# A decoder's attentions: four instead of twelve row pieces of the next unit ahead of the first scores

## The chip, the cores and the metric

The kernel runs on one core of a Trainium2 chip. The metric is the device time of one execution in microseconds, of which the shown runs give a median. A core has five engines with queues of their own: TensorE (PE, matrix products, with its weight loads shown as PEld), VectorE (DVE), ScalarE (ACT), GpSimd (POOL) and SyncE (SP), which here issues most of the DMAs. They wait for each other by semaphores, and each works off its instructions in the order written.

## The reference

The program is a decoder of two layers over 2 x 512 tokens of 256 values, with a context of 2 x 1024 rows. Each step is added to its input and normalised over the row:

```python
x = layernorm(x + retention(x))
x = layernorm(x + cross_attention(x, ctx))     # 16 heads, 512 queries, 1024 keys
x = layernorm(x + mixture_of_experts(x))       # 2 of 8 experts, and a shared one
x = layernorm(x + self_attention(x))           # 16 heads, 512 queries and keys
x = layernorm(x + gather_attention(x, ctx))    # keys: the best context row of each token
x = layernorm(x + fp4_mlp(x))
```

Three of these steps are softmax attentions over 2 x 16 heads of 16 values:

```python
scores = einsum('bhqd,bhkd->bhqk', Q, K) / sqrt(16)
out = einsum('bhqk,bhkd->bhqd', softmax(scores), V)
```

The softmax is computed with the maximum of each row of scores taken off.

## The kernel before

The three attentions share one function per engine, `attention(i, keys, ...)`: i = 0 with 1024 keys, 1 and 2 with 512. The 32 heads (both batches) go in eight units of four heads; the code calls a unit a quad. Scores are needed in two forms. A *row piece* (L539) is a matmul that has 128 queries of a head on the partitions and 512 keys along the row; from two of them, a *double* of 1024 columns, VectorE takes the negated row maxima in one reduce (L1044). A *score* (L551) is a matmul that has 128 keys on the partitions and the head's 512 queries along the row. The maxima, split into three bf16 parts, stand as three further rows in the query stack, so that a score comes out with its maximum taken off already. ScalarE takes the exponential (L1462), and a *value round* (L562) multiplies four heads' exponentials with the values, one round per 128 keys, in eight PE matmul records.

A unit has `steps` scores and as many row pieces: 32 in attention 0, and 16 in attentions 1 and 2. Banks set the order: the row pieces have room for two doubles (`row_double`), so the first piece of a double waits for the reduce of the double two before it (`row_free`); the scores have three banks, freed by ScalarE's exponentials.

The maxima of a unit go a longer way. When its last double is reduced, VectorE transposes them and makes the parts in five small steps (L1051 to L1059). SyncE writes them to DRAM (L1839) and, once they have landed, issues three reads into the query stack (L1842). TensorE waits for these (`negm_in`) ahead of the unit's first score. So the row pieces run ahead of the scores by a unit and a *lead*: while unit u is scored, TensorE issues the row pieces of unit u + 1 and the first ones of unit u + 2. TensorE's order is written out: first `steps + LEAD` row pieces, with LEAD = 12, then for each unit the wait and for each score m the score, in every fourth step a value round, and one row piece:

```python
for quad in range(QUADS):
    pe.wait_ge(sm[f"negm_in{quad % 2}"], 48 * (quad // 2 + 1))
    for m in range(steps):
        score_piece(quad, m)
        ...
        row_piece((quad + 1) * steps + LEAD + m)
```

A value round stands behind every fourth score, first behind score 6 (counted from 0); its place is between that score and the row piece of that step. VectorE's order is the maxima of unit 0, then `second_half`, then the maxima of unit 1 and so on. `second_half` does something in attention 1 alone: there VectorE scales and splits the queries and keys of the second batch into bf16 parts (L852 to L861) between the maxima of the first two units.

Of the kernel before, what the change touches and what calls it, by code (L numbers as in the profile page):

```python
# [55 lines left out]
QH = 4  # L56
QUADS = U // QH
LEAD = 12
Q_PARTS = (0, 0, 1, 1, 0, 2)
K_PARTS = (0, 1, 0, 1, 2, 0)  # L60
SLOTS = len(Q_PARTS)
EXTRA = SLOTS * HD
# [18 lines left out]
def wait(eng, sem, count):  # L81

    if not isinstance(count, int) or count > 0:
        eng.wait_ge(sem, count)
# [12 lines left out]
def decoder(nc, a, out):  # L97
    with ExitStack() as ctx:
# [207 lines left out]
        def _(pe):  # L306
# [85 lines left out]
            def stacks(g, round_, shared_keys=False):  # L392

                pe.wait_ge(q_staged[g], round_ * STAGED)
                if not shared_keys:
                    pe.wait_ge(k_staged[g], round_ * STAGED)
                elif g % DC == 0:
                    pe.wait_ge(k_staged[g // DC], round_ * STAGED)
                if round_ > 1 and g % DC == 0:
                    pe.wait_ge(rows_loaded[g // DC], ROWS_LOADED[round_ - 2])  # L400
# [111 lines left out]
            def attention(i, keys, ahead, second_half=lambda: None):  # L512

                sm = att_sems[i]
                pieces, shared = keys // P, i == 2
                steps = QH * pieces
                row_rows = KROWS if i == 0 else EXTRA

                def keys_at(u, at, n):

                    first = u // H * keys + at if shared else u * keys + at
                    return slice(first, first + n)

                def row_piece(r):

                    quad, m = divmod(r, steps)
                    if r >= QUADS * steps:
                        return
                    if r % (2 * steps) == 0:
                        stacks(r // (2 * steps), i + 2, shared)  # L530
                    double, half = divmod(r, 2)
                    if half == 0:
                        wait(pe, sm["row_free"], double - 1)
                    if keys == S2:
                        (h, t), at = divmod(m // 2, TJ), half * 512
                    else:
                        (h, t), at = divmod(m, TJ), 0
                    u = quad * QH + h
                    last = pe.matmul(row_double[double % 2][:, half * 512:(half + 1) * 512],  # L539
                                     qstack[0:row_rows, u * T + t * P:u * T + (t + 1) * P],  # L540
                                     kstack[0:row_rows, keys_at(u, at, 512)], start=True, stop=True)
                    if half:
                        last.then_inc(sm["row_full"], 1)

                def score_piece(quad, m):

                    n = quad * steps + m
                    wait(pe, sm["probs_ready"], n - NS + 1)
                    k, h = divmod(m, QH)
                    u = quad * QH + h  # L550
                    pe.matmul(act_bank[n % NS][:, :], kstack[0:KROWS - 1, keys_at(u, k * P, P)],  # L551
                              qstack[0:KROWS - 1, u * T:(u + 1) * T], start=True, stop=True).then_inc(sm["score_full"], 1)

                def value_round(quad, k):

                    if k == 0:
                        wait(pe, sm["out_moved"], quad)
                        pe.wait_ge(sm["values_placed"], quad + 1)
                    pe.wait_ge(sm["probs_ready"], quad * steps + QH * (k + 1))
                    for h in range(QH):  # L560
                        at = (h * pieces + k) * VW
                        last = pe.matmul(out_bank[h * VW:(h + 1) * VW, :], quad_values[quad % 2][:, at:at + VW],  # L562
                                         weights[(quad * steps + k * QH + h) % 8], start=(k == 0), stop=(k == pieces - 1))
                    last.then_inc(sm["pv_done"], 1)

                pe.wait_ge(dve_free, dr.n)
                for r in range(steps + LEAD):
                    if r == 4:
                        second_half()
                        pe.wait_ge(act_free, ar.n)  # L570
                    row_piece(r)
                for quad in range(QUADS):
                    pe.wait_ge(sm[f"negm_in{quad % 2}"], 48 * (quad // 2 + 1))
                    for m in range(steps):
                        score_piece(quad, m)
                        if m % QH == 2:
                            if m > 2:
                                value_round(quad, m // QH - 1)
                            elif quad:
                                value_round(quad - 1, pieces - 1)  # L580
                        row_piece((quad + 1) * steps + LEAD + m)
                        if quad == QUADS - 1 and m % (steps // TJ) == 1:
                            if m == 1:
                                pe.wait_ge(sm["row_free"], QUADS * steps // 2)
                            ahead(m // (steps // TJ))
                value_round(QUADS - 1, pieces - 1)
                pe.wait_ge(sm["out_moved"], QUADS)
# [10 lines left out]
            def project(i, t):  # L598
# [3 lines left out]
                mark["projected", i] = dr.n  # L602

            attention(0, S2, lambda t: project(0, t))


# [121 lines left out]

            transpose_by_dim(0)
            attention(1, T, transpose_heads, lambda: transpose_by_dim(1))  # L730

            transpose_x(3, TJ)
# [26 lines left out]
            for b in range(B):  # L759
                pe.wait_ge(gathered, 16 * TT)  # L760
                def emit(bank):
# [3 lines left out]
                    return last  # L765
                to_dve(emit)
            attention(2, T, lambda t: project(2, t))
            for t in range(TJ, TT):
                project(2, t)
# [609 lines left out]
        def _(act):  # L1379
# [160 lines left out]
            act.wait_ge(rest_ready, RESTS_BEFORE + 2)  # L1540
            for s, i in enumerate(Q_PARTS):
                if i == 2:
# [240 lines left out]
        def _(sp):  # L1783
# [24 lines left out]
            def stage(stack, part, keys, slots, staged, g):  # L1808

                b, c = divmod(g, DC)  # L1810
                for s, i in enumerate(slots):
                    sp.dma_start(
                        stack[s:EXTRA:SLOTS, g * UC * keys:(g + 1) * UC * keys].rearrange("d (h n) -> d h n", h=UC),
                        part[i][:, (c * B + b) * keys:(c * B + b + 1) * keys]).then_inc(staged[g], 16)
# [5 lines left out]
            def stage_queries(g, count):  # L1820
                sp.wait_ge(qparts_ready, count)
                stage(qstack, qparts, T, Q_PARTS, q_staged, g)

# [283 lines left out]
```

## Time and profile before

| what | before |
|---|---|
| median of 3 runs | 1032.23 us (1030.43 to 1032.44) |
| profiled execution, time | 1031.82 us |
| profiled execution, span | 1030.0 us |
| TensorE busy | 887.3 us, 86% |
| VectorE busy | 694.7 us, 67% |
| ScalarE busy | 433.2 us, 42% |
| GpSimd busy | 161.6 us, 16% |
| mean granted TensorE clock | 0.909 of full speed |

The span is the time from the first to the last instruction of the profiled execution; its own time is 1.8 us longer. All times in the rows are microseconds from the start of the span, unless they are a duration. A row of the timeline gives start, duration, engine, line, operation, what is written from what is read, and how many such instructions follow each other; in brackets stands the idle time of the engine before it and what ended that. The duration of a matmul contains its way through the array, so matmuls that follow each other overlap, and the distance of their starts tells more.

### The profile page before, as it was taken

To read this page: it belongs to the slowest core of one execution; us is meant where nothing else is said; L and a number is where in the kernel's file an instruction comes from. 1 tells how busy PE (TensorE), PEld (TensorE's weight loads), DVE (VectorE), ACT (ScalarE), POOL (GpSimd) and SP (SyncE) were. 2 spreads that over 40 slices of the span, in tenths; PEclk is the share of its full clock that TensorE was granted. 3 is DMA by queue.
4 is the path that set the end of the run, shared out by engine and by line. 5 is a ranking of instruction groups with operands and counts; after the bars stand their busy time and mean duration, and the time that the engine had idled before them with its cause. 6 is when DMAs were issued, how large, how long until landed. Compare 5 with 4: busy or idle time off the path is not lost. (4 is left out here: it accounts for less than half of the span.)

```text
span 1030.0 us, 12035 instructions
## 1 busy us (share of the span) xinstructions
PE 887.3 (86%) x4054; PEld 403.7 (39%) x4054; DVE 694.7 (67%) x1142; ACT 433.2 (42%) x833; POOL 161.6 (16%) x194
## 2 busy tenths in 40 slices
PE   6988988899999988998999935999786799976896
PEld 2565653122222225555666611222232122234563
DVE  4667877788888626315661389887377788747965
ACT  0200321388888981222222321777522177752222
POOL 2200122000000000662111141000114000011211
PEclk9986998599999998999999955999898599988998
DMA  8780077300003249212111352212322000110001
GB/s 280 195 270 7 13 162 155 60 2 7 14 14 115 75 160 349 85 24 67 47 42 36 106 123 63 70 26 68 98 71 58 9 10 26 26 38 1 1 0 41
DMA packets 76885, 77.56 MB, mean 75 GB/s; under 512 B 26806, under 2 KB 62216, under 8 KB 76424
## 3 DMA queue, kind: packets, MB, share of 16 engines
q1 hardware_dynamic: 73324, 70.78, 24.5%
q0 software_dynamic: 2640, 5.26, 1.6%
q10 hardware_dynamic: 864, 0.79, 0.3%
q8 instruction: 33, 0.54, 0.2%
q14 instruction: 24, 0.20, 0.1%
HBM read 40.11 MB, written 10.19 MB: 49 GB/s over the span
## 5 line engine op out<-in xcount | busy, mean ns | idle before, releaser
L1044 DVE TENSOR_REDUCE negmax<-row_banks 128x1 f32<-128x1024 f32 (+1 forms) x256 | 300.9, 1215 | 64.3 <-PE row_banks L539 64.2
L539 PE MATMUL row_banks<-arena 100*128 100x512 bf16 (+1 forms) x512 | 210.2, 432 | 49.7 <-DVE negmax L1044 28.8
L551 PE MATMUL act_bank<-arena 99*128 99x512 bf16 x512 | 193.1, 391 | 7.0 <-DMA arena<-max_scr 3.6
L539 PEld LDWEIGHTS row_banks<-arena 100*128 100x128 bf16 (+1 forms) x512 | 48.0, 101 | 220.3 <-DVE negmax L1044 156.6
L325 PE MATMUL row_banks<-arena,parts 128*128 (+1 forms) x324 | 92.3, 425 | 0.5 <-ACT parts L1415 0.5
L1462 ACT ACTIVATE pool<-act_bank 128x512 f32<-128x512 f32 x128 | 70.8, 598 | 51.5 <-PE act_bank L551 51.3
L1462 ACT ACTIVATE pool<-act_bank,maskbias 128x512 f32<-128x512 f32 x128 | 81.3, 688 | 17.1 <-PE act_bank L551 17.0
L1462 ACT ACTIVATE xT<-act_bank,maskbias 128x512 f32<-128x512 f32 x128 | 80.7, 690 | 10.4 <-PE act_bank L551 9.8
L551 PEld LDWEIGHTS act_bank<-arena 99*128 99x128 bf16 x512 | 49.1, 99 | 83.3 <-ACT pool L1462 25.7
L1462 ACT ACTIVATE xT<-act_bank 128x512 f32<-128x512 f32 x128 | 70.2, 606 | 17.6 <-PE act_bank L551 17.5
L562 PE MATMUL out_bank<-xT,arena 128*32 128x512 f32 x512 | 68.2, 605 | 2.2 <-ACT xT L1462 2.2
L562 PE MATMUL out_bank<-pool,arena 128*32 128x512 f32 x512 | 69.5, 615 | 0.3
L325 PEld LDWEIGHTS row_banks<-arena,parts 128*128 128x128 f32 x324 | 54.5, 191 | 16.3 <-issue 12.0
L325 PE MATMUL row_banks<-xT,wmat 128*128 128x512 f32 x96 | 47.5, 654 | 11.8 <-DMA wmat<-in_ret_qk 8.9
L1248 DVE TENSOR_TENSOR pool<-row_banks,pool 128x512 f32<-128x512 f32 x23 | 15.9, 691 | 59.5 <-PE row_banks L325 59.5
L1628 POOL COPY arena<-arena 128x256 f32<-128x256 f32 (+1 forms) x24 | 11.7, 494 | 250.4 <-PE out_bank L562 245.6
L325 PE MATMUL act_bank<-arena,parts 128*128 x92 | 43.4, 594 | 1.1 <-ACT parts L1489 1.1
L900 DVE TENSOR_TENSOR x<-row_banks,x 128x256 f32<-128x256 f32 x48 | 19.9, 414 | 35.6 <-PE row_banks L325 25.2
L1494 ACT ACTIVATE pool<-act_bank 128x512 f32<-128x512 f32 x23 | 13.7, 597 | 69.0 <-PE act_bank L325 69.0
L1676 POOL TENSOR_TENSOR parts<-pool,parts 128x512 bf16<-128x512 f32 (+1 forms) x22 | 25.5, 1161 | 102.3 <-DVE parts L861 102.3
L1422 ACT COPY arena<-act_bank 128x256 f32<-128x256 f32 x16 | 6.0, 372 | 79.0 <-PE act_bank L325 79.0
L1734 POOL DMA_INDIRECT y_scr<-pool,targets x23 | 23.1, 1006 | 98.3 <-DVE pool L1253 90.0
(217 smaller groups left out, 1205.2 us busy)
## 6 DMA issues: line engine op xcount, KB each, us to landing
arena<-parts SPq DMA_DIRECT2D x138, 128.0 KB, 2.4
arena<-in_w SPq DMA_DIRECT2D x26, 512.0 KB, 6.4
arena<-parts SPq DMA_DIRECT2D x24, 256.0 KB, 7.6
arena<-wmat SPq DMA_DIRECT2D x28, 128.0 KB
xs_scr<-in_zeros SPq DMA_DIRECT2D x1, 2944.0 KB, 12.7
parts<-xs_scr SPq DMA_DIRECT2D x23, 128.0 KB, 2.0
arena<-in_table SPq DMA_DIRECT2D x4, 512.0 KB, 7.8
arena<-in_ctxT SPq DMA_DIRECT2D x1, 2048.0 KB, 13.3
```

What stands on the lines that cost most here:

```text
L325: last = pe.matmul(dst, l, r, start=(i == 0), stop=(i == len(pairs) - 1))
L539: last = pe.matmul(row_double[double % 2][:, half * 512:(half + 1) * 512], qstack[0:row_rows, u * T + t * P:u * T + (t + 1) * P], kstack[0 ...
L551: pe.matmul(act_bank[n % NS][:, :], kstack[0:KROWS - 1, keys_at(u, k * P, P)], qstack[0:KROWS - 1, u * T:(u + 1) * T], start=True, stop=Tr ...
L562: last = pe.matmul(out_bank[h * VW:(h + 1) * VW, :], quad_values[quad % 2][:, at:at + VW], weights[(quad * steps + k * QH + h) % 8], start ...
L900: emptied(dve.tensor_tensor(xt_(t), bank()[:, 0:D], xt_(t), ALU.add))
L1044: dve.tensor_reduce(negmax[:, d * columns:(d + 1) * columns], row_double[n % 2].rearrange("p (c n) -> p c n", c=columns), X_AXIS, ALU.max, ...
L1248: emptied(dve.tensor_tensor(hs[j % 2], bank()[:, :], hs[j % 2], ALU.mult))
L1462: act.activation(weights[n % 8], act_bank[n % NS][:, :], ACT.Exp, bias=maskbias[:, at:at + 1] if i == 0 else 0.0).then_inc(sm["probs_ready ...
L1494: emptied(act.activation(hs[j % 2], bank()[:, :], ACT.Silu))
L1628: pool.tensor_copy(quad_values[quad % 2].rearrange("p (x two) -> p x two", two=2)[:, 0:each, 0], values[:, quad * each:(quad + 1) * each]) ...
L1676: pool.tensor_tensor(p[2][0:n, cols], ring[thirds[0] % len(ring)][0:n, :], p[1][0:n, cols], ALU.subtract).then_inc(ready, 1)
L1734: pool.indirect_dma_start(y_scr[:, :], bass.IndirectOffsetOnAxis(ap=targets[:, j:j + 1], axis=0), ys[j % YS_RING], None).then_inc(ys_store ...
```

## The change

The row pieces ahead of the first score are `steps + 4` instead of `steps + 12`. The missing lead is built up inside unit 0: behind the n-th score, row pieces are issued up to `steps + 4 + n * 3 // 2`, that is one and two by turns, and never beyond `steps + 12 + n`, which was the count before. The two counts meet at n = 16. In attentions 1 and 2 this is the end of unit 0, in attention 0 its middle. From there on the order is the one before.

```diff
+FIRST_LEAD = 4
...
-                for r in range(steps + LEAD):
+                for r in range(steps + FIRST_LEAD):
                     if r == 4:
                         second_half()
                         pe.wait_ge(act_free, ar.n)
                     row_piece(r)
+                issued = steps + FIRST_LEAD
                 for quad in range(QUADS):
                     pe.wait_ge(sm[f"negm_in{quad % 2}"], 48 * (quad // 2 + 1))
                     for m in range(steps):
...
-                        row_piece((quad + 1) * steps + LEAD + m)
+                        n = quad * steps + m + 1
+                        due = min(n + steps + LEAD, steps + FIRST_LEAD + n * 3 // 2)
+                        while issued < due:
+                            row_piece(issued)
+                            issued += 1
```

## Rows read from the trace of the kernel before

**Rows 1.** The page's costliest groups of instructions: the maxima.
```profile
L1044 DVE TENSOR_REDUCE negmax<-row_banks 128x1 f32<-128x1024 f32 (+1 forms) x256 | 300.9, 1215 | 64.3 <-PE row_banks L539 64.2
```

**Rows 2.** Timeline, a group of four scores in attention 2: start us, us, what.
```profile
828.21 1.07 PE L562 MATMUL out_bank<-xT,arena 128*32 128x512 f32 x8
...
829.21 0.39 PE L539 MATMUL row_banks<-arena 96*128 96x512 bf16 x1
...
830.07 2.35 DVE L1044 TENSOR_REDUCE negmax<-row_banks 128x2 f32<-128x1024 f32 x2 [0.49 <-PE row_banks L539]
...
830.75 0.38 PE L551 MATMUL act_bank<-arena 99*128 99x512 bf16 x1
...
831.06 1.06 PE L562 MATMUL out_bank<-pool,arena 128*32 128x512 f32 x8
```

**Rows 3.** Chain of waits, units 1 to 5 of attention 2: start us, us, what.
```profile
839.31 0.39 PE row_banks L539
...
888.03 0.39 PE row_banks L539
```

**Rows 4.** Timeline of the start of attention 0.
```profile
183.90 0.21 DVE L1051 STREAM_TRANSPOSE negmax_t<-negmax 128x32 f32<-128x32 f32 x1
...
185.02 0.35 SPq L1839 DMA_DIRECT2D max_scr<-negparts  x1
...
189.96 1.88 SPq L1842 DMA_DIRECT2D arena<-max_scr  x3
...
193.30 0.61 PE L551 MATMUL act_bank<-arena 99*128 99x512 bf16 x1 [2.60 <-DMA arena<-max_scr]
```

**Rows 5.** Timeline of attention 1, its start and unit 1's first score.
```profile
627.32 1.88 SPq L1842 DMA_DIRECT2D arena<-max_scr  x3
...
634.58 7.05 DVE L1044 TENSOR_REDUCE negmax<-row_banks 128x2 f32<-128x1024 f32 x6
...
635.85 2.17 PE L539 MATMUL row_banks<-arena 96*128 96x512 bf16 x4 [10.11 <-DVE negmax L1044]
...
640.16 0.63 PE L551 MATMUL act_bank<-arena 99*128 99x512 bf16 x1
...
652.85 0.38 PE L551 MATMUL act_bank<-arena 99*128 99x512 bf16 x1
```

**Rows 6.** Timeline of attention 2, its start and unit 1's first score.
```profile
813.69 0.34 SPq L1839 DMA_DIRECT2D max_scr<-negparts  x1
...
815.18 1.84 SPq L1842 DMA_DIRECT2D arena<-max_scr  x3
...
819.17 0.63 PE L551 MATMUL act_bank<-arena 99*128 99x512 bf16 x1
...
832.72 0.38 PE L551 MATMUL act_bank<-arena 99*128 99x512 bf16 x1
```

**Rows 7.** Stretches: us, busy us of each engine, then TensorE's granted clock (PEclk).
```profile
core 0: us, PE busy (x) PEld busy (x) DVE busy (x) ACT busy (x) POOL busy (x), PEclk, DMA share, GB/s
193.30:207.46 14.16, 14.15 (x57) 3.82 (x58) 8.38 (x7) 10.52 (x17) 0.00 (x0) 0.72 0.00 0
640.16:652.85 12.69, 12.69 (x58) 3.80 (x56) 10.71 (x14) 8.24 (x16) 0.00 (x0) 0.81 0.10 22
812.50:818.70 6.20, 4.50 (x9) 0.66 (x10) 6.03 (x11) 0.00 (x0) 0.00 (x0) 0.50 0.04 6
819.17:832.72 13.55, 13.55 (x57) 3.72 (x56) 10.71 (x14) 9.30 (x17) 0.00 (x0) 0.75 0.03 4
```

**Rows 8.** Timeline of attention 0's first scores, up to the 17th.
```profile
198.15 0.63 PE L539 MATMUL row_banks<-arena 100*128 100x512 bf16 x1
...
198.58 0.63 PE L551 MATMUL act_bank<-arena 99*128 99x512 bf16 x1
...
201.01 0.48 PE L539 MATMUL row_banks<-arena 100*128 100x512 bf16 x1
...
207.46 0.38 PE L551 MATMUL act_bank<-arena 99*128 99x512 bf16 x1
```

## The prediction

> **What bounds the kernel now.** I read the page's costliest groups first: the maxima (L1044), 1.2 us per double of row pieces, lead the list [rows 1]. Next I read the timeline of a settled attention [rows 2]. From one value round (L562) to the next, with four row pieces (L539) and four scores (L551), it is 831.06 - 828.21 = 2.85 us. Matmuls start 0.22 us apart (829.21 to 830.75 in seven steps), so eight take 1.76 and the value round holds TensorE for the other 1.09. VectorE needs 2.35 us for its two reduces in that time. So TensorE bounds the settled attention and VectorE is close behind. The chain of waits shows that every later unit of the last attention takes the same time [rows 3]: (888.03 - 839.31) / 4 = 12.18 us, against 4 x 2.85 = 11.40 of groups. A delay at the start of unit 1 isn't worked off; it stays to the end of its attention, and what follows hangs on the attention's last outputs. So I add the delays of the three attentions.
>
> Then I read the start of each attention in the timeline. In attention 0 the maxima of unit 0 leave at 185.02, the three reads that put them into the query stack are issued from 189.96 on, and the first score waits until 193.30; the lead was done 2.60 before [rows 4]. In attention 1 VectorE splits the other half's operands between the maxima of units 0 and 1: its reduces go on at 634.58, TensorE gets its next row piece at 635.85 after 10.11 us of standing, and the first score comes at 640.16 [rows 5]. In attention 2 the reads are issued at 815.18 and the first score comes at 819.17 [rows 6]. Last I read the granted clock by stretches [rows 7]. Ahead of the third first score it is 0.50, that is 1.2 GHz; from the first score to the one that I compare below its mean is 0.72, 0.81 and 0.75. Between the levels 0.5 and 1 these means put the rise to 2.4 GHz 7.9, 4.8 and 6.8 us behind the first score (14.16 x 2 x 0.28, and so on).
>
> **The change, part by part.** Instructions, DMAs and waits stay the same in kind and number; only TensorE's order changes, and no queue is passed. Eight row pieces per attention move from ahead of the wait for the maxima to between the first sixteen scores, by turns one and two. From the sixteenth score on both orders have the same lead, so I compare the time of the score behind it: the 17th in attention 0, the first of unit 1 in the others. Before, it is 207.46 [rows 8], 652.85 [rows 5] and 832.72 [rows 6].
>
> *What is removed* is the lead's time ahead of the first score. In attention 0 it lies under the wait for the reads, which stay where they are: gain 0. There a score came 3.34 us after the issue of the first read (189.96 to 193.30), so in attention 2 it can come at about 815.18 + 3.4 = 818.6 instead of 819.17: gain 0.6. In attention 1 the same sum gives 627.32 + 3.4 = 630.7, and score 0 runs 9.5 us earlier. But row piece 20 stands behind it. That needs a bank whose reduce is VectorE's first after the split, so TensorE stands again until 635.85 [rows 5], and score 1 comes after it.
>
> *What is added* is counted in starts of matmuls, 0.427 us apart at 1.2 GHz (198.15 to 198.58 [rows 8]). With nine row pieces among them, score 6 starts 15 x 0.427 = 6.40 us after score 0: 199.70 in attention 0, 825.0 in attention 2. In attention 1, with score 0 done, it is 14 x 0.427 after 635.85: 641.83. ScalarE doesn't hold this up, as the extra row pieces leave it more time per score than before. Then comes a value round: from score 6 to the row piece behind it 2.43 us at 1.2 GHz (198.58 to 201.01 [rows 8]), and 0.31 + 1.00 = 1.31 at 2.4 GHz [rows 2].
>
> From here the work is at 2.4 GHz, and **VectorE is the bound**. A group of four scores now has six row pieces, three doubles. TensorE alone needs 10 x 0.22 + 1.09 = 3.3 us, three reduces need 3 x 1.175 = 3.53 (7.05 for six [rows 5]). And the two don't fit into each other: the sixth row piece waits for the second of these reduces, the value round stands behind it, and the next double behind that. So a group takes 0.41 (row piece to reduce: the double's second piece starts 2 x 0.22 behind 829.21, the reduce at 830.07 [rows 2]) + 2 x 1.175 + 0.09 (reduce to row piece, 635.76 to 635.85 [rows 5]) + 0.22 (to the score) + 0.31 + 1.00 = 4.38 us instead of 2.85. Two such groups and four starts of 0.22 make 9.64 from the row piece behind the first value round to the compared score. In attentions 1 and 2 the small steps that close the maxima of unit 1 fall into this too. They hold VectorE for about 1.0 us (183.90 to the hand-over at 185.02 [rows 4]), mostly while the value round runs; working it through leaves 0.17: 9.8.
>
> When the clock rises in the new stream no row shows. I take the mean of the three, 6.5 us, from the start of the unbroken stream (635.85 in attention 1). That puts the first value round nearly wholly at 2.4 GHz, at 1.35 to 1.4. Attention 0: 199.70 + 1.35 + 9.64 = 210.7, 3.2 later than 207.46. Attention 1: 641.83 + 1.4 + 9.8 = 653.0, 0.2 later. Attention 2: 825.0 + 1.35 + 9.8 = 836.2, 3.4 later. Sum: **+6.8 us**. Lower end: with the rise after 4.8 us only 11 starts are at 1.2 GHz, the other three or four take 0.22 and some 0.3 of waits for reduces. That gives 210.2, 652.6 and 835.6, together +5.4. Upper end: value round still at 1.2 GHz, 2.43 in each, together +10.0.
>
> The maxima of unit 1 come later too. From their last reduce it is 1.1 us to the hand-over and 4.9 to the landing (813.69 to 818.6), and the first score of unit 1 comes 9.8 - 0.41 - 2.35 = 7.0 behind that reduce. One microsecond of slack is left, so I cost this at nothing; a read that takes longer is a wait by as much.
>
> **The rivals.** *Absorbed.* If the eight moved row pieces cost TensorE's time alone, at 2.4 GHz and with no wait for reduces, they cost 8 x 0.22 = 1.8 in attention 0 and 1.2 in attention 2. Attention 1 then gains what VectorE allows: eight reduces from 634.58 end at 644.0, the compared score comes 7.0 later, 1.9 early. Sum +1.1: 1032.9. Against it: the clock is low for most of the first sixteen scores [rows 7], and three reduces need 3.53. 10%.
>
> *Later clock.* In attention 0 TensorE would idle from 185 on until 193.30; in attention 2 from about 813.5, where it is now busy for 4.50 of 6.20 us [rows 7]. If the rise comes one group later, a value round and a group run at 1.2 GHz: 1.1 + (10 x 0.427 + 2.0 - 4.38) = 3.0 us more for a stage, 1041.6 for one, 1047.6 for all. Against it: in the third stage the clock is at 1.2 GHz already before the change, and the new stream has no gaps. 10%. The Trainium skill (TensorE: Matmul & The Clock Gate, "HAM oscillation — how this bites in real kernels") holds that a long enough idle gap sends TensorE back to the low clock, so that the next burst starts slow; by it the shorter lead speaks against the change, and the trace agrees in so far as the bursts behind the present waits start slow.
>
> *Faster.* If the scores of attention 1 could run on from 630.7 while VectorE splits, its stage would move by the whole 9.5 us, and the sum would be 3.2 + 3.4 - 9.5 = -2.9: 1028.9. It decides at row piece 20: only if that needn't wait for VectorE. For it speaks that TensorE is idle there for 10 us; against it that those 10.11 us are a wait for this very reduce [rows 5], and the order is score 0, row piece 20, score 1. 6%, with what I may have overlooked.
>
> **How the numbers follow.** The sum is made against the profiled execution, 1030.0 of span and 1031.8 of time; the median of the runs is 1032.2, 0.4 above. 1031.8 + 6.8 = 1038.6, with a range of its own of 1037.2 to 1041.8. The forecast has 74%, absorbed 10, later clock 10, faster 6. Absorbed is no change, within 0.2% or 2.1 us, about what a measurement of this kernel can tell: 10%. Slower 84%, faster 6%. The range takes in the absorbed case and one late clock: 1033 to 1042.
>
> **What the profile would show.** Right: the first score of attention 0 still some 3.3 us behind the first read's issue, and no earlier; in attention 1 a lone score about 9 us ahead of the others' present start, then a wait of some 4.5 us for a reduce; in each first unit, once the clock is up, value rounds about 4.4 us apart and row pieces waiting for reduces; in the units after it 12.18 us as before. Wrong: value rounds below 3.5 us apart there (VectorE isn't the bound), a compared score that isn't some 3 us late in attentions 0 and 2, or a delay that is gone some units later.

## The result, and the profile after

| | before | after |
|---|---|---|
| median of 4 runs each | 1032.34 us (1030.43 to 1033.21) | 1041.45 us (1039.62 to 1043.37) |
| ratio, 95% interval | | 1.0088 (1.0067 to 1.0109) |
| profiled execution, time and span | 1031.82, 1030.0 us | 1039.62, 1037.8 us |
| TensorE busy | 887.3 us | 882.5 us |
| VectorE busy | 694.7 us | 693.7 us |
| mean granted TensorE clock | 0.909 | 0.912 |

The change makes the kernel slower by 9.1 us (0.0088 x 1032.3, interval 6.9 to 11.3). 6.8 were forecast, 1038.6 us with a range of 1033 to 1042. The engines have no more to do than before, TensorE even 4.8 us less, mainly as its 512 row pieces take 422 ns in the mean instead of 432. So the lost time is waiting.

The page's costliest groups, after (busy us and mean ns, then idle us just before and what ended them):

```profile
L1050 DVE TENSOR_REDUCE negmax<-row_banks 128x1 f32<-128x1024 f32 (+1 forms) x256 | 300.3, 1215 | 72.2 <-PE row_banks L540 71.9
L540 PE MATMUL row_banks<-arena 100*128 100x512 bf16 (+1 forms) x512 | 204.7, 422 | 47.5 <-DVE negmax L1050 26.6
```

Against [rows 1] the maxima cost the same, and VectorE stands 7.9 us longer ahead of them (64.3 to 72.2), nearly all of it for row pieces. The first unit of attention 0 in the timeline of after shows why:

```profile
186.12 0.35 SPq L1845 DMA_DIRECT2D max_scr<-negparts  x1
191.40 1.88 SPq L1848 DMA_DIRECT2D arena<-max_scr  x3
194.63 0.61 PE L552 MATMUL act_bank<-arena 99*128 99x512 bf16 x1 [8.59 <-DMA arena<-max_scr]
...
200.94 1.07 PE L563 MATMUL out_bank<-pool,arena 128*32 128x512 f32 x8
201.94 0.39 PE L540 MATMUL row_banks<-arena 100*128 100x512 bf16 x1
202.36 3.49 DVE L1050 TENSOR_REDUCE negmax<-row_banks 128x1 f32<-128x1024 f32 x3 [0.89 <-PE row_banks L540]
203.64 0.39 PE L540 MATMUL row_banks<-arena 100*128 100x512 bf16 x1 [0.45 <-DVE negmax L1050]
204.78 0.39 PE L540 MATMUL row_banks<-arena 100*128 100x512 bf16 x1 [0.31 <-DVE negmax L1050]
205.31 1.07 PE L563 MATMUL out_bank<-xT,arena 128*32 128x512 f32 x8
209.69 1.06 PE L563 MATMUL out_bank<-pool,arena 128*32 128x512 f32 x8
...
211.57 0.38 PE L552 MATMUL act_bank<-arena 99*128 99x512 bf16 x1
```

TensorE now stands 8.59 us for the maxima where it stood 2.60 [rows 4], and the first score comes no earlier: 3.23 us behind the first read's issue, before 3.34. The row pieces taken out from under that wait come back between the scores. There both engines wait in turn: the row piece of 203.64 for a reduce (0.45), that of 204.78 for the next (0.31), and VectorE 0.89 for the row piece that stands behind the value round. VectorE's three reduces, 3.49 us, and this wait fill the group. The value rounds are 4.37 us apart (200.94, 205.31, 209.69), against 2.85 in a settled attention [rows 2]. From the hand-over of unit 0's maxima to the compared score it is 211.57 - 186.12 = 25.45 us, before 207.46 - 185.02 = 22.44 [rows 4, 8].

Attention 1, timeline of after:

```profile
632.00 1.88 SPq L1848 DMA_DIRECT2D arena<-max_scr  x3
...
635.23 0.61 PE L552 MATMUL act_bank<-arena 99*128 99x512 bf16 x1 [4.79 <-DMA arena<-max_scr]
...
639.27 2.35 DVE L1050 TENSOR_REDUCE negmax<-row_banks 128x2 f32<-128x1024 f32 x2
...
640.54 0.61 PE L540 MATMUL row_banks<-arena 96*128 96x512 bf16 x1 [4.71 <-DVE negmax L1050]
...
657.44 0.38 PE L552 MATMUL act_bank<-arena 99*128 99x512 bf16 x1
```

All of this attention lies 4.68 us later than before (632.00 against 627.32 [rows 5]). With that taken off, the lone score comes at 630.55, and the next row piece at 635.86, when it came before. It stood 4.71 us for the first reduce behind VectorE's split of operands. From the reads' issue to the compared score it is 25.44 us, before 25.53.

Attention 2, timeline of after, up to the first value round of unit 1:

```profile
819.90 1.84 SPq L1848 DMA_DIRECT2D arena<-max_scr  x3
...
823.11 0.61 PE L552 MATMUL act_bank<-arena 99*128 99x512 bf16 x1 [4.77 <-DMA arena<-max_scr]
...
830.26 0.39 PE L540 MATMUL row_banks<-arena 96*128 96x512 bf16 x1
...
840.04 0.38 PE L552 MATMUL act_bank<-arena 99*128 99x512 bf16 x1
...
840.87 0.39 PE L540 MATMUL row_banks<-arena 96*128 96x512 bf16 x1 [0.45 <-DVE negmax L1050]
...
841.85 1.06 PE L563 MATMUL out_bank<-xT,arena 128*32 128x512 f32 x8
```

The first score is 3.21 us behind the reads' issue (before 3.99 [rows 6]), and the compared score 840.04 - 819.90 = 20.14 behind it (before 17.54). The row piece of 840.87, the one behind unit 1's first score, still waits for a reduce. Unit 1's first value round comes 1.81 us behind its first score. Before it was 1.18, counted from the 832.72 of [rows 6]; timeline of before:

```profile
833.90 1.06 PE L562 MATMUL out_bank<-xT,arena 128*32 128x512 f32 x8
```

The chain of waits, units 1 to 5 of attention 2, after:

```profile
847.26 0.39 PE row_banks L540
...
895.98 0.39 PE row_banks L540
```

That is 48.72 / 4 = 12.18 us for each unit, as before [rows 3]. Last the stretches from the first score to the compared one, in attention 1 from the row piece of 640.54 on (the column behind POOL is the granted clock):

```profile
core 0: us, PE busy (x) PEld busy (x) DVE busy (x) ACT busy (x) POOL busy (x), PEclk, DMA share, GB/s
194.63:211.57 16.94, 15.03 (x65) 4.12 (x65) 12.23 (x11) 11.40 (x17) 0.00 (x0) 0.87 0.00 0
640.54:657.44 16.90, 15.40 (x63) 4.14 (x64) 14.27 (x17) 8.60 (x15) 0.05 (x1) 0.83 0.15 37
823.11:840.04 16.93, 15.12 (x64) 3.98 (x65) 13.00 (x16) 10.25 (x17) 0.00 (x0) 0.88 0.02 3
```

By the means, read as in the prediction, the clock rose 4.4, 5.7 and 4.1 us into these streams (16.94 x 2 x 0.13, and so on). Before, the same reading of [rows 7] gave 7.9, 4.8 and 6.8.

What becomes of whole attentions is read from the timeline, from the first row piece to the start of the last value round, in us:

| | attention 0 | attention 1 | attention 2 | sum |
|---|---|---|---|---|
| before | 164.51 to 381.70: 217.19 | 608.19 to 734.89: 126.70 | 802.00 to 916.10: 114.10 | 457.99 |
| after | 165.61 to 386.45: 220.84 | 613.07 to 739.74: 126.67 | 806.72 to 923.78: 117.06 | 464.57 |
| difference | +3.65 | -0.03 | +2.96 | +6.6 |

The span grew by 7.8. The other 1.2 lie outside the attentions, 1.1 of them ahead of attention 0, where the two kernels are the same.

### The profile page after: what moved, and what is told of

The parts are those of the page before. It is cut to its first block and busy times, and to the rows that moved or that the text cites. A ratio compares the mean times of both kernels' runs of the same rounds, so it can differ in the third digit from the quotient of the medians.

```text
span 1037.8 us, 12035 instructions
## 1 busy us (share of the span) xinstructions
PE 882.5 (85%) x4054; PEld 403.0 (39%) x4054; DVE 693.7 (67%) x1142; ACT 436.1 (42%) x833; POOL 161.9 (16%) x194
## 5 line engine op out<-in xcount | busy, mean ns | idle before, releaser
L1050 DVE TENSOR_REDUCE negmax<-row_banks 128x1 f32<-128x1024 f32 (+1 forms) x256 | 300.3, 1215 | 72.2 <-PE row_banks L540 71.9
L540 PE MATMUL row_banks<-arena 100*128 100x512 bf16 (+1 forms) x512 | 204.7, 422 | 47.5 <-DVE negmax L1050 26.6
```

The costliest lines, as they stand in the source:

```text
L1050: dve.tensor_reduce(negmax[:, d * columns:(d + 1) * columns], row_double[n % 2].rearrange("p (c n) -> p c n", c=columns), X_AXIS, ALU.max, ...
```

## The experiments

The theory was the prediction's: unit 0's catch-up groups are bound by VectorE and by the order of TensorE's queue. Its rivals are that the loss is TensorE's clock, and that the delay or the gain arises elsewhere. Beside the times stands the median of the kernel before in the same comparison: 1032.79 (33 runs) for the first four kernels, 1033.24 (29) for the next four, 1032.94 (31) for the last four. "Stage" is the time from the hand-over of unit 0's maxima to the compared score, before 22.44, 27.04 and 19.03 us for the three attentions, after 25.45, 26.94 and 21.63.

### The change in one attention each

```diff
-FIRST_LEAD = 4
+FIRST_LEAD = (4, 12, 12)      # e1; (12, 4, 12) in e2, (12, 12, 4) in e3
```

> The shorter first lead in attention 0 alone. If the delay arises in each first unit by itself, the 17th score comes 16.9 us after the first instead of 14.2, and the time is 2.8 us above the kernel before. If the 9.1 us of the whole change come from elsewhere (the clock in other stages, later waits), the stage shows 2.8 all the same, but the time differs from it by more than its interval.

> The shorter first lead in attention 1 alone. By the row piece that stops TensorE until the split is over: a lone score, then the standing, the first score of unit 1 within 0.5 us of its place before, time within 1 us. By the rival that the scores use the time of the split: some 9 us faster.

> The shorter first lead in attention 2 alone. As for attention 0: the first score 0.8 us earlier, the first score of unit 1 2.6 us later, time 2.6 us above. The three parts together would be 5.3; what the whole change has beyond that isn't in the first units.

| | median us | ratio (95%) | its stage | its attention, from first row piece to last value round |
|---|---|---|---|---|
| e1, attention 0 | 1036.73 | 1.0037 (1.0019 to 1.0056) | 25.50 | 221.17, +4.0 |
| e2, attention 1 | 1034.68 | 1.0013 (0.9992 to 1.0034) | 26.54 | 126.39, -0.3 |
| e3, attention 2 | 1037.77 | 1.0058 (1.0037 to 1.0078) | 21.95 | 117.64, +3.5 |

The loss sits in attentions 0 and 2, and in each only in the attention that is changed. In attention 1 the change is worth nothing that shows (1.3 us by the ratio, -0.8 to 3.5), so the rival "faster" is out: the row piece behind the lone score came 5.3 us after it, with TensorE standing for 4.69 of them. The time of e3 is a miss: 6.0 us (3.8 to 8.1) where 2.6 were expected and its attention grew by 3.5. The parts add up to 11.1 us by the medians (3.8 + 1.3 + 6.0) and to 7.2 by the attentions; the whole gave 9.1 and 6.6.

### Half the reduce in the catch-up, in the kernel after and in the kernel before

Both kernels take the maximum over half of each row only, in unit 1's doubles and the first six of unit 2.

```diff
-    dve.tensor_reduce(negmax[...], row_double[n % 2]..., X_AXIS, ALU.max, negate=True)
+    of_row = row_double[n % 2].rearrange("p (c n) -> p c n", c=columns)
+    if doubles <= n < 2 * doubles + 6:
+        of_row = of_row[:, :, 0:512 // columns]
+    dve.tensor_reduce(negmax[...], of_row, X_AXIS, ALU.max, negate=True)
```

> The changed kernel, with the maxima of unit 1 and of the first six doubles of unit 2 taken from half of each row only (left out: the other half of those maxima), in all three attentions: VectorE's reduces there take some 0.65 instead of 1.18 us. If VectorE bounds the first units, the value rounds stand 3.3 us apart instead of 4.4 (TensorE's own time), and attentions 0 and 2 get back some 2 us each, the time falls to 4 to 5 us under the changed kernel. If the moved row pieces cost TensorE's time and the clock's alone, nothing changes.

> The kernel before with the same halved reduces as in the changed kernel's run (left out: half of the maxima of unit 1 and of six doubles of unit 2). If VectorE bounds the first units only where the row pieces come three doubles to a group, little changes here: attention 0 nothing, attention 1 some 1 us earlier as its lead after the split goes faster, attention 2 at most 0.5, value rounds still 2.85 us apart; time 1 to 2 us lower. If VectorE was the bound before as well, the stages fall by 2 us each.

Shortened in the kernel after (e4): 1031.43 us, 0.9983 (0.9963 to 1.0004). Its value rounds in attention 0, timeline:

```profile
200.31 1.06 PE L563 MATMUL out_bank<-pool,arena 128*32 128x512 f32 x8
203.67 1.06 PE L563 MATMUL out_bank<-xT,arena 128*32 128x512 f32 x8
207.04 1.06 PE L563 MATMUL out_bank<-pool,arena 128*32 128x512 f32 x8
```

They are 3.36 apart instead of 4.37, close to the 3.3 that the prediction counted for TensorE alone. From the first score to the compared one it is 14.22 us, about the 14.16 of before [rows 7]; in attention 2 it is 15.05, where after has 16.93 and before 13.55. Shortened in the kernel before (e6): 1032.39 us, 0.9982 (0.9966 to 0.9998); once the clock is up the value rounds stay 2.85 apart, and the first-score stretch gets no shorter, with 14.58 us in attention 0 and 14.48 in attention 2. So in attentions 0 and 2 VectorE bounds the kernel after and didn't bound the one before. In attention 1 the same edit gains 2.3 us of stage before (24.70) and 1.5 after (25.48): there VectorE was the bound already. In the kernel after, the edit gives back 10 us by the medians, where 4 to 5 were expected and the attentions explain 464.57 - 456.81 = 7.8. With it, the change costs 2.6 us of attention (456.81 against e6's 454.24) instead of 6.6, and by the two ratios nothing that shows. No run moves the value round in TensorE's queue; that its place adds VectorE's 0.89 us of waiting to each group is read from the timeline of after.

### The kernel after once more

> The changed kernel once more, beside the next three. By the three first units alone (5.5 us in the profile, from the hand-over of unit 0's maxima to the compared score) the time is 1.0053 of the kernel before; if something outside them belongs to the change, the ratio stays near the 1.0088 of the first runs.

1041.29 us, 1.0077 (1.0054 to 1.0100). The attentions are 219.82, 127.79 and 117.33 us long, 6.95 more than before. The loss is repeatable. Its gap to the attentions isn't shown here: by the ratio the loss is 8.0 us, with an interval from 5.6 to 10.3.

### Attention 1 with the scores ahead

Only attention 1 is changed: seven scores run during VectorE's split, and then three row pieces come behind each score.

```diff
+FIRST_LEAD = (12, 4, 12)
+due = min(n + steps + LEAD, steps + FIRST_LEAD[i] + (max(0, n - 6) * 3 if i == 1 else n))
```

> Attentions 0 and 2 as before the change; in attention 1 a first lead of four, then seven scores with no row piece between them, then three row pieces per score until the lead is twelve. If it was row piece 20 behind score 0 that kept the scores out of the time of the split, seven scores and a value round now lie in it, and VectorE's back-to-back reduces (from the end of the split eight to the end of unit 1's maxima, then 7 us) bound the rest: the first score of unit 1 comes 1.3 to 1.9 us earlier than in the kernel before. If that time can't be used, it comes as late as before or later.

1031.82 us, 0.9984 (0.9969 to 1.0000). The end of the stage in its timeline:

```profile
652.50 1.94 PE L563 MATMUL out_bank<-pool,arena 128*32 128x512 f32 x8
...
654.77 0.63 PE L552 MATMUL act_bank<-arena 99*128 99x512 bf16 x1
...
655.62 0.38 PE L552 MATMUL act_bank<-arena 99*128 99x512 bf16 x1
```

The value round stands behind the fifteenth score, so 654.77 is the sixteenth and 655.62 the compared one. From the hand-over at 628.18 the stage is 27.44 us, 0.4 longer than before, where 1.3 to 1.9 less were expected: seven scores moved by 9 us gained nothing. The three attentions together are as long as before (458.0). Two stretches of this kernel:

```profile
core 0: us, PE busy (x) PEld busy (x) DVE busy (x) ACT busy (x) POOL busy (x), PEclk, DMA share, GB/s
639.50:649.40 9.90, 7.01 (x30) 1.54 (x28) 9.73 (x13) 2.99 (x5) 0.00 (x0) 0.97 0.11 29
649.40:654.77 5.37, 5.27 (x17) 0.91 (x17) 3.67 (x4) 1.79 (x3) 0.00 (x0) 0.50 0.42 107
```

VectorE is busy for 9.73 of 9.90 us in the first; TensorE waits for it, and then is granted 0.50 up to the sixteenth score. With the scores out of the way, the reduces set the pace. The Trainium skill (TensorE: Matmul & The Clock Gate, "A second HAM failure mode: psum-queue depth-cycling") describes that cycling through PSUM banks can idle TensorE often enough for its clock to swing; this stretch agrees in so far as the clock falls once, from 0.97 to 0.50, behind waits of 0.31 to 1.44 us.

### The kernel before with TensorE kept busy

e8 puts products that nobody reads into `out_bank`, one to three per double of the lead and more where TensorE would stand; the first value round writes over them. e9 leaves attention 1 alone and loads ScalarE's table for Exp ahead.

```diff
+def filler(n):
+    for _ in range(n):
+        pe.matmul(out_bank[:, :], qstack[0:EXTRA, 0:P], kstack[0:EXTRA, 0:512], start=True, stop=True)
 ...
     row_piece(r)
+    if r % 2 and i != 1:                 # e9; in e8 in attention 1 too, with 36 in its split
+        filler(1 if r // 2 in few else 3)
+filler((10, 0, 0)[i])
 ...
+if i != 1:                               # e9
+    act.activation(warm[:, :], eps[:, :], ACT.Exp)
```

> The kernel before with matmuls of no use put between the first row pieces of each attention and into the waits (one to three behind each double, 36 in the split of attention 1, 10 in the wait for the reads of attention 0), written to the bank that the value rounds use later. If it is the low clock that makes the first units long, the clock is at 2.4 GHz at the first score, the stage from first score to compared score falls to some 11.5 to 12 us in each attention, 1 to 2.5 us less, and the time falls by 3 to 6 us. If the clock isn't worth that, or the filling delays the row pieces by as much, the time is the same or higher.

> The kernel before with the filling matmuls in attentions 0 and 2 only, and ScalarE's exponential table loaded ahead of their first scores by one small activation. The first units run at 2.4 GHz from the first score: from the hand-over of unit 0's maxima to the compared score 19.7 us in attention 0 instead of 22.4, 16.9 in attention 2 instead of 19.0, attention 1 as before; time 4 to 5 us below the kernel before. If the clock's worth is given back elsewhere, the time is within 2 us of it.

| | median us | ratio (95%) | first score to compared score | stages |
|---|---|---|---|---|
| e8 | 1031.88 | 0.9977 (0.9962 to 0.9993) | 11.93, 11.23, 12.10 | 20.58, 28.86, 17.76 |
| e9 | 1031.08 | 0.9968 (0.9948 to 0.9988) | 10.69, 14.79, 11.23 | 18.95, 29.15, 16.88 |

In attention 0 of e9 the stretches ahead of the first score and behind it read:

```profile
187.00:192.30 5.30, 5.01 (x23) 1.88 (x22) 3.80 (x4) 0.00 (x0) 0.00 (x0) 1.00 0.07 15
192.30:202.99 10.69, 10.46 (x56) 3.28 (x57) 8.20 (x7) 9.02 (x16) 0.00 (x0) 1.00 0.01 2
```

Useless products ahead of a dense stretch give it 2.4 GHz from its first score, and in e8 it is 2.2 us shorter in attention 0 (14.16 to 11.93). The Trainium skill (TensorE: Matmul & The Clock Gate, "HAM oscillation — how this bites in real kernels") advises to restructure a loop that waits for DMAs so that TensorE stays warm; staying warm is worth that much here. In e8 a new cost came out: the fourth score waited 1.05 us for ScalarE, whose table load of 1.28 us had been nearly covered by slow scores; the load ahead of time took the stretch to 10.69. The times fell by 2.4 and 3.3 us; 3 to 6 and 4 to 5 were expected. Attention 1 lost about 2 us in both. In e8 the products ran out before the split's end, TensorE stood 1.96 us for a reduce, and they went on at 1.2 GHz between the row pieces that VectorE was waiting for. In e9 attention 1 is the one of before, and there the clock rose only 9.7 us behind the first score instead of 4.8. Why isn't shown; e1 and e3, also with this order there, have stages of 26.65 and 27.11 us.

### Fills in attentions 0 and 2, scores ahead in attention 1

e10 joins e9 and e7. e11 also issues the catch-up row pieces of attention 1 twice, which keeps TensorE busy while VectorE reduces.

```diff
+for _ in range(2 if i == 1 and steps + 4 <= r < 2 * steps + LEAD else 1):
     last = pe.matmul(row_double[double % 2][...], ...)
```

> The same, and in attention 1 seven scores in the time of the split, as in the run before that tried this alone: there the compared score came only 0.5 us earlier behind the hand-over, as the clock fell while TensorE waited for reduces. So 0.5 us below the kernel without it.

> The same, with each row piece between the split of attention 1 and the end of its unit 0 issued twice into its bank, so that TensorE has more to do while VectorE bounds. If it was the falling clock that ate the gain there, the clock stays at 2.4 GHz and the compared score comes some 2 us earlier than in the kernel before; if VectorE's reduces alone set that place, it stays within 0.5 us of the run without doubling.

The 0.5 us that the expectation of e10 takes over from e7 belong to the sixteenth score there; the compared one came 0.4 us late. e10: 1030.65 us, 0.9969 (0.9952 to 0.9987), stages 19.47, 26.70 and 16.88. e11: 1028.19 us, 0.9950 (0.9931 to 0.9969), stages 19.20, 26.71 and 16.88. e11 is the fastest kernel of the study, by the ratio 5.2 us (3.2 to 7.1) ahead of the one before, and some 13 ahead of the one after. Attention 1's stretch in e10, its slow part, and the same stretch in e11:

```profile
634.50:650.08 15.58, 11.81 (x47) 2.67 (x48) 13.49 (x16) 4.79 (x9) 0.00 (x0) 0.89 0.22 58
646.70:650.10 3.40, 3.40 (x14) 0.55 (x13) 1.46 (x2) 1.16 (x3) 0.00 (x0) 0.57 0.66 176
```

```profile
634.70:650.69 15.99, 15.14 (x71) 4.78 (x70) 14.37 (x17) 5.01 (x9) 0.00 (x0) 1.00 0.22 55
```

The clock was repaired, 0.89 to 1.00, and the stage didn't move (26.70, 26.71). That doesn't show that the clock is worth nothing here, as the extra products also delay the reduces (eight take 9.77 instead of 9.13 us). e7 has the order of e10 in attention 1 and a lower clock (0.50 for 5.37 us, in e10 0.57 for 3.40), and its stage is 0.7 us longer. What the clock alone is worth in attention 1 stays open; products that delay the reduces don't win it. Why e11's median is still 2.5 us below e10's, with attentions only 1.7 us shorter in sum, these runs don't say.

### The kernel after with TensorE kept busy

The fills of e9, without its table load, in the kernel after, with 36 products in attention 0's wait and 16 in attention 2's.

> The changed kernel with filling matmuls between the first row pieces and in the waits of attentions 0 (36) and 2 (16), so that its first scores start at 2.4 GHz. If VectorE's bound in the catch-up is the main part of the loss, the stage of attention 0 from first to compared score is still some 15.6 us, 3.5 more than the 11.9 of the order before at that clock, and the value rounds stay 4.4 us apart. If the low clock at the first scores made the loss, the stage falls below 13 us.

1042.10 us, 1.0077 (1.0050 to 1.0105). First score to compared score: 15.84 us in attention 0 and 15.95 in attention 2, where the kernel before with fills has 11.93 and 12.10 (e8). The value rounds of attention 0 in its timeline:

```profile
198.44 1.06 PE L563 MATMUL out_bank<-pool,arena 128*32 128x512 f32 x8
...
202.81 1.07 PE L563 MATMUL out_bank<-xT,arena 128*32 128x512 f32 x8
...
207.19 1.07 PE L563 MATMUL out_bank<-pool,arena 128*32 128x512 f32 x8
```

4.37 and 4.38 us apart, the same as without fills, now at 2.4 GHz from the first score on. In attention 0 before gains 2.2 us from the clock and after 1.1. So the clock is not what the change costs: at the high clock throughout, the catch-up costs 3.9 us in both attentions.

## Why the prediction was right, and where it was not

- **No gain from the shorter lead in attention 0.** Right: the first score stayed 3.23 us behind the reads' issue, and TensorE's wait grew by some 6 us, about what the row pieces taken away had filled. Between store and reads lay 5.28 us, before 4.94; over all kernels of the study it is 4.2 to 5.5, so this 0.34 isn't the change's.
- **The lone score in attention 1.** Right: a score 630.55 on the old scale (630.7 forecast), then a wait of 4.71 for VectorE. The stage moved by -0.09 (+0.2 forecast).
- **VectorE as the bound of the catch-up.** Right: a group took 4.37 (4.38 forecast). From the row piece behind the first value round to the compared score it was 211.57 - 201.94 = 9.63 in attention 0 and 840.04 - 830.26 = 9.78 in attention 2 (9.64 and 9.8). e4 shortens the groups to 3.36 by the reduces alone, e12 shows them unmoved by the clock.
- **The clock's rise.** Mis-sized. The term put it 6.5 us into the stream, with 4.8 as the early bound; it came after 4.4, 5.7 and 4.1, two of three outside the bounds. In attention 0 the stretch of e1 and e5 is as short (16.87 and 16.93). The stretches from the first score on are 16.94, 16.90 and 16.93 us, where 17.4, 17.15 and 17.6 were forecast, 1.4 us less in sum. The stages grew by 3.0, -0.1 and 2.6, together 5.5 instead of 6.8.
- **No cost behind the compared score.** Missed. "From the sixteenth score on both orders have the same lead" holds for TensorE's order, not for VectorE's backlog. The reduces are still late by a part of a group, one more row piece waits (0.45 at 840.87), and the first value round of unit 1 is a further 0.63 us late (1.81 against 1.18). With it the two slowed attentions grew by 3.65 and 2.96, not by 3.0 and 2.6; in attention 2 the last units give 0.3 back. The units between are 12.18 us long, as forecast, and the maxima of unit 1 were in time: no wait for their reads stands ahead of 840.04.
- **The sum.** The three attentions grew by 6.6 us, 6.95 in e5, and 6.8 were forecast. That is partly luck: the early clock took away about what the backlog added. The medians say 9.1 and 8.0; 1041.45 lies 2.9 us above the forecast, just below the upper end of its own range, 1041.8. That end was put there for a value round at 1.2 GHz, and none came: from score 6 to the row piece behind the value round it was 1.31 us in all three attentions. Of the 9.1, 6.6 lie in the attentions and 1.2 outside them in the two profiles. The other 1.3 is that the profiled run of after lies 1.8 below its median and that of before 0.5.
- **The rivals.** Absorbed would have made attention 0's stretch from the first score on 14.16 + 1.8 = 16.0 us long, without waits for reduces; it is 16.94, and 16.93 in e5, with such waits in each group. The late clock is refuted: it rose earlier in two of three attentions. Faster fell with e2, and with e7, where seven scores did run during the split and the stage got no shorter.

What stays open is the 1.0 to 2.5 us by which after's medians (8.0 to 9.1) exceed its attentions (6.6 to 6.95), and the like in e3. Of the two intervals, 6.9 to 11.3 and 5.6 to 10.3, the second holds the growth of its attentions. Outside the attentions the profiles of all kernels take between 572.0 and 578.1 us, and that of before is the lowest of them. Part of it is the tail behind the last value round, which takes about 114.0 us in most of them and 115.8 in e5, e6 and e12; both levels come with either order.

## What to carry to other kernels

Work that lies under a wait for a DMA is free there; moved into a stretch where another engine is near its bound, it costs that engine's time and the waits that the queue's order adds, here 4.37 us for a group of six row pieces instead of 2.85 for one of four. So price a moved instruction by what the engine behind it must do and by who stands queued behind its wait, and follow the backlog past the point where the orders meet. If a wait can't be filled with useful work, useless products ahead of a dense stretch were worth 2.2 and 1.5 us in two attentions (e8, attentions 0 and 2), where the clock set the pace. In attention 1, where VectorE's reduces were behind, products between the row pieces delayed them and gained nothing.

## What the runs showed of the hardware that wasn't expected

- More idle time ahead of the stretch didn't delay the clock's rise in attention 0: after 8.59 us of standing it came 4.4 us into the stream, before, after 2.60 us, 7.9 us.
- The clock can fall in the middle of a busy stage: in e7 it is 0.97 for 9.90 us, in which TensorE is busy for 7.01 and waits 1.44 us at most at once, and 0.50 for the following 5.37.
- ScalarE's table load of 1.28 us showed in full only once TensorE was fast: it made a score wait 1.05 us in e8. The Trainium skill (ScalarE: Activation LUTs, "What ACT_TABLE_LOAD costs") gives about 1.28 us for the load and about 1.38 us for a drain; the first part agrees, and in e8 the exponential began 1.29 us after the load's start (193.59 to 194.88), so the second doesn't show here behind the load.
